# Reordering every engine's program in an attention and FFN kernel written out in full

### What does this kernel compute?

```python
x = x + attention(ctx, ctx, layernorm(x), mask, Wv, bv, Wk, bk, Wq, bq, Wo, bo)
h = relu(layernorm(x) @ W1 + b1)
x = x + h @ W2 + b2
# attention: q, k, v = projections with bias; energy = q . k for each head, -1e20 where mask is 0
#            softmax(energy / 4) @ v, then @ Wo + bo
```

### What was edited?

All 37 steps are straight code now, with constant wait values. On TensorE both batches' plain scores come first, then both batches' shifted scores, with projections and FFN products between them. The second FFN product of a group runs wholly in the step of its first one (stage F; Y adds it to the output in the next step). The exponentials and the transposed maxima have a buffer for each batch. The three PSUM banks are shared out anew, the key projection comes before the query projection, the second layer norm is applied a step earlier, the mask is read a step earlier, and VectorE, ScalarE and SyncE take their work in a new order. Zeroing the query strips and the low parts of W1 and W2 move from VectorE to GpSimd, and wo, w1 and w2 are loaded later. The core of the diff:

```diff
-        minus_max, max_rows = sb("minus_max", [P, HEADS]), sb("max_rows", [HEADS, S])
-        probs = sb("probs", [P, HEADS, S])
+        minus_max, max_rows = sb("minus_max", [P, HEADS]), [sb(f"max_rows{i}", [HEADS, S]) for i in range(GB)]
...
-        FILLS = [("xnT", "A", "C", xnT_lo_done, 1), ("q", "A", "B", q_out, 1), ("x2T", "G", "A", x2T_lo_done, 1),
-                 ("k", "A", "C", k_out, 1), ("h0", "G", "B", hid_out, 4), ("h1", "G", "C", hid_out, 4),
-                 ("h2", "G", "A", hid_out, 4), ("h3", "G", "B", hid_out, 4), ("v", "A", "C", v_done, 1),
-                 ("f", "G", "A", y_done, 1), ("o", "C", "B", x2_done, 1)]
+
+        FILLS = [("x2T", "F", "A", x2T_lo_done, 1), ("xnT", "A", "B", xnT_lo_done, 1), ("k", "A", "C", k_out, 1),
+                 ("h0", "F", "A", hid_out, 4), ("h1", "F", "B", hid_out, 4), ("q", "A", "C", q_out, 1),
+                 ("v", "A", "A", v_done, 1), ("h2", "F", "B", hid_out, 4), ("h3", "F", "C", hid_out, 4),
+                 ("o", "C", "A", x2_done, 1), ("f", "F", "B", y_done, 1)]
         BANK_OF = {name: bank[b] for name, _, b, _, _ in FILLS}
...
-        def over_steps(eng, run_step):
-
-            first = LAG["F"] + (GROUPS - LAG["F"]) % 2
-            for k in range(first):
-                run_step(Step(0, k, False))
-            with eng.Fori(0, (GROUPS - first) // 2) as pair:
-                run_step(Step(pair, first, True))
-                run_step(Step(pair, first + 1, True))
-            for k in range(GROUPS, GROUPS + LAG["F"]):
-                run_step(Step(0, k, False))
...
+                if st.k <= 1:
+                    set_strips(st.k)
+                for n, stage in (("w1", "B"), ("w2", "C")):
+                    if st.k == LAG[stage]:
+                        pool.wait_ge(w_split_hi, list(w_cols).index(n) + 1)
+                        nc.gpsimd.tensor_tensor(w_lo[n][:, :], w_raw[:, w_at[n]:w_at[n] + w_cols[n]],
+                                                w_hi[n][:, :].bitcast(fp32), ALU.subtract).then_inc(ffn_split, 1)
...
                 def max_rows_out(j):
 
-                    alone(act, act_passed, maxT_mm, st.count("B", GB, j + 1))
-                    alone(act, act_passed, max_rows_in, st.count("B", 16 * GB, 16 * j))
-                    nc.scalar.activation(max_rows[:, :], max_ps, ACT.Copy).then_inc(max_rows_done, 1)
-
-                def max_rows_move(j):
-                    alone(act, act_passed, max_rows_done, st.count("B", GB, j + 1))
+                    after(act, maxT_mm, st.count("B", GB, j + 1))
+                    after(act, max_rows_in[j], st.count("B", 16, 0))
+                    nc.scalar.activation(max_rows[j][:, :], max_ps, ACT.Copy).then_inc(max_rows_done, 1)
+                    act.wait_ge(max_rows_done, st.count("B", GB, j + 1))
                     act.dma_start(q_strips[st.parity("B")][ROW_MAX::STRIP, :, j * S:(j + 1) * S],
-                                  max_rows[:, :]).then_inc(max_rows_in, 16)
+                                  max_rows[j][:, :]).then_inc(max_rows_in[j], 16)
 
                 def exps(j, half):
-                    alone(act, act_passed, shifted_mm, st.count("B", GB, j + 1))
-                    alone(act, act_passed, attn_mm, st.count("B", GB, j))
-                    nc.scalar.activation(probs[:, half * 8:half * 8 + 8, :], scores[half][:, :, :], ACT.Exp,
+                    after(act, shifted_mm, st.count("B", GB, j + 1))
+                    after(act, attn_mm, st.count("B", GB, j + 1 - GB))
+                    nc.scalar.activation(probs[j][:, half * 8:half * 8 + 8, :], scores[half][:, :, :], ACT.Exp,
                                          scale=SCORE_SCALE).then_inc(probs_done, 1)
...
                 if st.has("C"):
                     attn_evac("C", 1)
+                if st.has("F"):
+                    transposed_hi("F", "x2T", x2T_mm, x2T_hi, x2T_hi_done, hid_mm, st.count("F", 4, 0))
                 if st.has("A"):
                     transposed_hi("A", "xnT", xnT_mm, xnT_hi, xnT_hi_done, q_mm, st.count("A", 1, 0))
                 if st.has("B"):
                     max_rows_out(0)
-                    max_rows_move(0)
+                if st.has("F"):
+                    hidden(0)
+                    hidden_hi(0)
+                if st.has("B"):
+                    max_rows_out(1)
+                if st.has("F"):
+                    hidden(1)
+                    hidden_hi(1)
                 if st.k == LAG["A"]:
-                    weights_hi("wv", "wo")
+                    weights_hi("wv")
                 if st.has("A"):
                     queries_out()
-                if st.has("G"):
-                    transposed_hi("G", "x2T", x2T_mm, x2T_hi, x2T_hi_done, hid_mm, st.count("G", 4, 0))
                 if st.has("B"):
                     exps(0, 0)
-                if st.k == LAG["A"]:
-                    weights_hi("w1", "w2")
-                if st.has("B"):
                     exps(0, 1)
-                if st.has("G"):
-                    hidden(0)
-                    hidden_hi(0)
-                    hidden(1)
-                    hidden_hi(1)
-                if st.has("B"):
-                    attn_evac("B", 0)
-                if st.has("G"):
+                if st.k == LAG["B"]:
+                    weights_hi("wo", "w1")
+                if st.k == LAG["C"]:
+                    weights_hi("w2")
+                if st.has("F"):
                     hidden(2)
                     hidden_hi(2)
                 if st.has("B"):
-                    max_rows_out(1)
-                if st.has("G"):
+                    exps(1, 0)
+                if st.has("F"):
                     hidden(3)
-                if st.has("B"):
-                    max_rows_move(1)
-                if st.has("G"):
                     hidden_hi(3)
                 if st.has("B"):
-                    exps(1, 0)
                     exps(1, 1)
-
-            over_steps(act, run_step)
+                    attn_evac("B", 0)
...
+                if st.has("Y"):
+                    after(dve, f_mm, st.count("Y", 1, 1))
+                    after(dve, x2_bias_done, st.count("Y", 1, 1))
+                    y = x2_bias[st.parity("Y")]
+                    nc.vector.tensor_tensor(y[:, :, :], BANK_OF["f"][:, :, :], y[:, :, :], ALU.add).then_inc(y_done, 1)
                 if st.has("B"):
                     maxima(0)
+                if st.has("F"):
+                    transposed_lo("F", "x2T", x2T_hi, x2T_lo, x2T_hi_done, x2T_lo_done)
                 if st.has("A"):
                     transposed_lo("A", "xnT", xnT_hi, xnT_lo, xnT_hi_done, xnT_lo_done)
-                if st.has("G"):
-                    alone(dve, dve_passed, x2T_mm, st.count("G", 1, 0))
-                    normalise("G", x2, c_mv, c_rstd, c_pow, x2n, x2n_done)
-                if st.has("F"):
-                    alone(dve, dve_passed, f_mm, st.count("F", 1, 1))
-                    alone(dve, dve_passed, x2_bias_done, st.count("F", 1, 1))
-                    y = x2_bias[st.parity("F")]
-                    nc.vector.tensor_tensor(y[:, :, :], BANK_OF["f"][:, :, :], y[:, :, :], ALU.add).then_inc(y_done, 1)
-                if st.has("A"):
-                    mask_out()
-                if st.has("C") and st.has("A"):
+                    keys_out()
+                if st.has("B"):
+                    maxima(1)
+                if st.has("C"):
                     reciprocals(0)
-                if st.has("G"):
-                    transposed_lo("G", "x2T", x2T_hi, x2T_lo, x2T_hi_done, x2T_lo_done)
+                    reciprocals(1)
+                if st.has("F"):
+                    hidden_lo(0)
+                    hidden_lo(1)
                 if st.k == LAG["A"]:
                     weights_lo("wv")
-                    set_query_zeros(0)
-                if st.k == LAG["B"]:
-                    weights_lo("w1", "w2")
                 if st.has("A"):
-                    keys_out()
-                if st.has("C"):
-                    if not st.has("A"):
-                        reciprocals(0)
-                    reciprocals(1)
+                    values_out()
                 if st.has("N"):
                     par = st.parity("N")
-                    alone(dve, dve_passed, x_loaded[par], st.count_alternate("N", 16, 16))
+                    after(dve, x_loaded[par], st.count_alternate("N", 16, 16))
                     statistics("N", x_in[par], n_stats, n_mv, n_var, n_bn, n_ag, n_var_done)
-                if st.has("B"):
-                    maxima(1)
-                if st.has("G"):
-                    hidden_lo(0)
-                    hidden_lo(1)
+                if st.has("F"):
                     hidden_lo(2)
                 if st.has("N"):
-                    alone(dve, dve_passed, xnT_mm, st.count("N", 1, 0))
+                    mask_out()
+                    after(dve, xnT_mm, st.count("N", 1, 0))
```

(186 more changed lines are left out.)

180 lines of the change are left out of this document (87 added, 93 removed).

### Where does the old version spend its time?

The page is one execution under the profiler, slowest core; times in us unless marked ns, Lnnn a source line. Parts: engine busy times, 40 slices in busy tenths (PEclk is TensorE's granted clock), DMA queues, the critical chain, the costliest instruction groups (busy, mean ns, idle before and its releaser), DMA issues.

```text
span 887.5 us, 29519 instructions
## 1 busy us (share of the span) xinstructions
PE 828.3 (93%) x11072; PEld 775.7 (87%) x11072; DVE 636.3 (72%) x1096; ACT 428.9 (48%) x775; POOL 300.8 (34%) x300
## 2 busy tenths in 40 slices
PE   4768999999999999999999999999999999999987
PEld 3657999999999999999999999999999999999886
DVE  5667777777777777777777877767687776776673
ACT  3235444555544455554455554445555444554542
POOL 5133323433332442333344233234333324432230
PEclk9699999999999999999999999999999999999999
DMA  7323322233332223332222333222233322222110
GB/s 245 98 79 93 103 75 80 83 87 90 102 99 64 78 77 102 90 102 80 78 81 78 90 102 102 72 78 84 84 90 102 101 64 79 74 72 62 49 49 24
DMA packets 66686, 76.41 MB, mean 86 GB/s; under 512 B 6608, under 2 KB 53584, under 8 KB 66400
## 3 DMA queue, kind: packets, MB, share of 16 engines
q1 hardware_dynamic: 65376, 75.46, 28.8%
q10 hardware_dynamic: 1280, 0.53, 0.2%
HBM read 32.91 MB, written 8.39 MB: 47 GB/s over the span
## 4 chain that ended last, share of the span: by engine, by line
PE 84%; issue 6%; ACT 5%; DMA 2%; DVE 2%; SPq 1%; POOL 1%; ACTq 0%; POOLq 0%; DVEq 0%
PE bank_B L626 21%; PE bank_A L626 20%; PE scores L639 17%; PE bank_C L626 15%; PE attn_ps L673 7%; ACT probs L392 4%; PE bank_C L683 2%; PE bank_A L683 1%; DMA w_raw<-in_wv 1%; DVE minus_max L505 1%; PE attn_ps L657 1%; DMA q_strips<-max_rows 1%; DMA k_strips<-k_sb 0%; DVE xnT_lo L510 0%; ACTq L218 0%
## 5 line engine op out<-in xcount | busy, mean ns | idle before, releaser
L505 DVE TENSOR_REDUCE minus_max<-scores 128x8 f32<-128x1024 f32 x128 | 150.7, 1219 | 109.6 <-PE scores L639 109.5
L392 ACT ACTIVATE probs<-scores 128x1024 f32<-128x1024 f32 x128 | 124.2, 1022 | 160.0 <-PE scores L639 160.0
L626 PE MATMUL bank_A<-w_hi,hid_lo 128*128 128x256 f32 x512 | 150.4, 294 | 1.1 <-DVE hid_lo L515 1.1
L626 PE MATMUL bank_A<-w_lo,hid_hi 128*128 128x256 f32 x512 | 144.6, 282 | 0.0
L626 PE MATMUL bank_A<-w_hi,hid_hi 128*128 128x256 f32 x512 | 144.5, 282 | 0.0
L329 POOL TENSOR_TENSOR numer<-numer,denom 128x512 f32<-128x512 f32 x32 | 41.2, 1287 | 303.6 <-DVE denom L543 303.6
L515 DVE TENSOR_TENSOR hid_lo<-hid,hid_hi 128x512 fp32r<-128x512 f32 x128 | 102.8, 824 | 47.4 <-ACT hid_hi L414 47.3
L543 DVE RECIPROCAL denom<-denom 128x256 f32<-128x256 f32 x64 | 111.1, 1738 | 2.5 <-DMA denom<-attn_raw 2.4
L639 PE MATMUL scores<-k_strips,q_strips 31*128 31x128 f32 x2048 | 77.2, 288 | 30.5 <-ACT probs L392 26.9
L626 PEld LDWEIGHTS bank_A<-w_hi,hid_lo 128*128 128x128 f32 x512 | 97.6, 191 | 5.5 <-DVE hid_lo L515 1.1
L639 PEld LDWEIGHTS scores<-k_strips,q_strips 31*128 31x128 f32 x2048 | 65.3, 191 | 40.9 <-issue 22.1
(11 more groups left out here) (98 smaller groups left out, 2108.9 us busy)
## 6 DMA issues: line engine op xcount, KB each, us to landing
x_in<-in_x SPq DMA_DIRECT2D x32, 256.0 KB, 2.6
ctx_in<-in_ctx_t SPq DMA_DIRECT2D x32, 256.0 KB, 2.9
q_strips<-q_sb SPq DMA_DIRECT2D x64, 128.0 KB, 2.5
k_strips<-k_sb SPq DMA_DIRECT2D x64, 128.0 KB
x_res<-in_x SPq DMA_DIRECT2D x32, 256.0 KB, 2.6
numer<-attn_raw SPq DMA_DIRECT2D x32, 256.0 KB, 2.4
denom<-attn_raw SPq DMA_DIRECT2D x32, 256.0 KB, 2.5
out<-x_bias SPq DMA_DIRECT2D x32, 256.0 KB, 2.2
```

The costliest lines, as they stand in the source:

```text
L392: nc.scalar.activation(probs[:, half * 8:half * 8 + 8, :], scores[half][:, :, :], ACT.Exp, scale=SCORE_SCALE).then_inc(probs_done, 1)
L505: nc.vector.tensor_reduce(minus_max[:, half * 8:half * 8 + 8], scores[half][:, :, :], axis=AX.X, op=ALU.max, negate=True).then_inc(max_don ...
L626: ins = nc.tensor.matmul(out_ap, lhs(a, k), rhs(b, k), start=first and n == 0, stop=last and n == len(runs) - 1)
```

### How long did it take before?

| | |
|---|---|
| time, median of 3 runs | 889.76 us (889.59 to 892.43) |
| the profiled execution: its own time, and its span | 889.35 us, 887.5 us |
| instructions | 29519 |
| busy share of the span | TensorE 93%, VectorE 72%, ScalarE 48%, GpSimd 34% |
| one maximum over eight heads (L505), two for a batch | 1219 ns |
| one exponential over eight heads (L392), two for a batch | 1022 ns |
| one reciprocal (L543), two for a group | 1738 ns |
| GpSimd in the last step: numer, attn_hi, attn_lo | 1.31, 0.95, 1.60 us |
| timeline: start of the last product before TensorE's hole at 407.13 us | 406.16 us, products 0.12 us apart |

### Faster or slower?

The kernel now needs 1.5% less time.

The changed kernel takes 875.98 us (median of 4 runs, 875.43 to 878.46) against 889.67 us for the kernel before: a ratio of 0.985, with a 95% interval of 0.982 to 0.989. It is 13.7 us faster, where 32 us had been forecast. The profiled execution took 876.10 us, its span is 874.3 us.

A forecast was written before the change was run, and what follows sets the result against it. The prediction took TensorE to bound the steady part. From 889.8 us it took 24 (steady steps), 8 (filling) and 1 (drain) and added 2 (new small waits): about 858 us, range 848 to 872.

The forecast's parts named there:

- The gain in the steady part: Plain scores of batch 1 no longer wait for batch 0's exponentials; step 26.05 to about 25.2 us, minus 24 us over 28.
- That every other chain would be ready: In a steady step, each other chain is ready before its consumer; maxima of batch 1 closest, a few tenths to spare.
- new small waits: Small waits that the change newly brings, place not named: plus 2 us.
- The filling part: Between 20 and 60 us: score chains overlap, zeroing and the splitting of W1 and W2 leave VectorE; 8 us less.
- the overlap of the two batches: Between 20 and 60 us, the batches' score chains, before one after the other, now overlap; part of the 8 us less.
- The drain: The end of the kernel keeps its chain: 0 to 2 us less.
- Straight code: Straight code in place of the loop costs nothing visible; the already straight stretch 800:830 is 98% busy.

### Why was the prediction half right?

**The gain in the steady part: right in size, wrong in place.** The forecast was 24 us over 28 steps from a TensorE that no longer waits for the exponentials; the step fell from 26.10 to 25.29 us, 22.7 us over 28 steps, and the waits for exponentials from 26.9 us in 33 places to 3.6 us in 4. This is the main cause of the measured outcome: by the starts in both traces 0.71 of the 0.81 us a step lie directly before the plain scores. But the forecast put the hole at the plain scores of batch 1, and it was at those of batch 0 of the next group, which need the exponentials of batch 1 and had 12 products ahead of them. With products moved ahead of batch 1's plain scores in the kernel before, the wait stayed (27.0 us in 33 places) and the time rose to 909.0 us; with 12 products moved ahead of batch 0's, the steady waits went. The changed kernel puts the attention of batch 0, a quarter of the first FFN product, the output projection and all 48 products of the second FFN product there. That the size came out is partly luck: the change fills the hole where it really was, by a rearrangement that the forecast did not credit with it.

**That every other chain would be ready: right, and not to be had cheaply.** The one-call move in the kernel before closed the hole and still gave only 0.25 us a step (883.2 us), because the transpose of the maxima and the query products began to wait, 0.46 us a step. The changed kernel has TensorE busy for 25.00 of 25.00 us in a steady window, and its trace lists no wait of TensorE from step 5 to step 32; the 2 us that the forecast added for new small waits were not needed there. How close it is was seen when its second layer norm's transposes were moved 2 us later: 26.4 us a step, 909.1 us. A small part of the gain is not the wait at all: products behind scores or attention take 1.61 us for 12 in place of 1.41 to 1.44. With the shifted scores of batch 1 and the attention of batch 0 side by side there is one such change fewer in a step, about 0.2 us; but a transpose of maxima now stands directly behind plain scores and takes 0.21 us in place of 0.11. That leaves 0.10 us a step, some 3 of the 22.7 us; this share was read from the traces and not run by itself. (The Trainium skill, "TensorEngine Tiling (Array Packing)", under "Key Properties", says that a change of the tiling mode drains TensorE; the 0.17 to 0.20 us agree, and the page has no figure.)

**The filling part: the step that failed.** "I estimate 8 us less" for the first 60 us was measured as 9.4 us more up to the start of step 5 (103.3 against 93.9 us), 17 us of the 18 us by which the forecast missed. It counted as a gain that "zeroing and the splitting of W1 and W2 leave VectorE", and asked what VectorE is rid of, not what it does while GpSimd works. The two subtractions on GpSimd take 4.6 us each, and beside each one of VectorE's operations on SBUF stands still: the low part of wo took 5.0 us for 0.63, a sum over two columns 2.7 us for 0.17, both ahead of work that TensorE waits for. Without these subtractions the kernel takes 869.2 us (6.8 us less), with them on VectorE 871.8 us (4.1 us less, and step 5 starts at 99.8 us). So giving the split to GpSimd explains some 4 us of the 9.4 by experiment; the rest is read from traces. The Trainium skill describes such stalls in "SBUF — State Buffer", section "Who interferes with whom": VectorE and GpSimd share a port pair; a VectorE instruction with two SBUF inputs contends with a GpSimd one that reads SBUF, a VectorE instruction in a two-port mode contends with any, and the one that is issued later waits until the other is done; on this chip reductions, and operations with at most one SBUF input outside those modes, do not contend. The trace agrees: the sum of a PSUM bank and x_res took 0.68 us beside GpSimd's operation, the maxima 1.22 us each as everywhere. By that page, the move of the split had a price on VectorE that the forecast put at nothing.

**What else was missed in the filling part.** About 2.9 us of the 9.4 is work that moved: step 4 now holds both halves of the second FFN product, 24 products more than before. Another part is, as the trace reads, the order: the second layer norm's transposes stand third on TensorE, right behind the output projection of the step before while there are no second FFN products yet to cover the chain, and TensorE idles 6.7 us there, 4.1 us even without GpSimd's subtractions. The one run that moved these transposes left step 4 at 33.7 us, so that reading is not shown. A third part is the clock: over 60 to 80 us TensorE was granted 0.76, where it was 1.00 before, and the transposes and 12 products from 78.8 to 82.6 us took 3.9 us, against 2.4 us for the same in the steady part. How the excess divides among these was not run separately. Nor did the overlap of the two batches shorten step 2 (24.6 against 23.9 us): it met the normalisation of x, 4.65 us in place of 0.74 beside GpSimd's operations. With GpSimd's zeroing of the second strips moved ahead of it that stall shrank to 2.0 us and step 2 to 17.9 us in the one run with a trace, but the median stayed at 875.8 us.

**The drain.** 0 to 2 us less were forecast; from step 33 to the end it is 63.0 us in both kernels. It has 24 products fewer, but the output projection of the last group (847.5 us) is followed by the 48 second products of the group before (5.8 us), and only then come the second layer norm's transposes, on which the end depends; before, 12 of the 48 ran ahead of the projection, while it was waited for. This was read from the trace and not tried.

**Straight code.** It cost nothing that the traces show, as said: the kernel before took 25.98 us for its straight step at 798.6 us and 26.10 on average over steps 5 to 32, and the changed one has TensorE full over all its straight steps.

### What carries over to other kernels?

Before filling a wait, find by start times which instance of a line waits (which batch, which step), since one line stands for all of them; then check every chain that passes the moved work, for in a full queue one moved call cost 2.2% in the kernel before and 3.8% in the changed one. Before giving work to GpSimd to free VectorE, ask which of VectorE's operations on SBUF will stand still beside it, and put it where VectorE is idle or works on PSUM. Count filling and draining as stretches of their own: here a gain of 22.7 us in the steady steps lost 9.4 us in the first five.

### What did the runs show of the hardware?

- A busy TensorE hides short waits: in the run with one call moved ahead of batch 0's plain scores two windows show 25.00 and 24.85 of 25.00 us busy, and yet its step is 0.56 us longer than the changed kernel's, 0.46 us of it because of waits that only the weight loads' rows and the stretched pieces of the chain show (0.27 us for a transpose of 0.11).
- GpSimd slows VectorE in the steady part too: a pair of normalisations took 2.60 us (404.66 to 407.25 us) beside two GpSimd operations that ended at 407.10 us, in place of 0.73 us, and VectorE's busy time rose by 110 us with four instructions fewer; TensorE has no wait there.
